# Softmax normalised ahead of the flips, and attention output by column strips, in an audio-tower kernel

## The edit

The exponentials of `ker1` are summed over the landmarks and divided by their sum by VectorE while the tokens are still on the partitions, ahead of the flips to k1T; the flips wait for that and are issued one step later (`k1Ta` and `k1Tb`). The attention output is then computed transposed: for each pair of heads the 32 columns of `res2` are the weights, the 236 tokens of k1T are streamed, and the result lands on 32 PSUM partitions, so that the four pairs fill 128 channels. The two columns of row sums in `res2`, the division by them, and the two flips of the attention output fall away; ScalarE copies the PSUM tile to `attT` in the step of the output, and the projection with the layer norm behind it is issued one step earlier.

```diff
-AT = {"o": (0, 2), "aT": (1, 3), "wo": (2, 4), "nT2": (5, 7), "gate": (6, 8),
+AT = {"o": (0, 2), "wo": (1, 3), "nT2": (5, 7), "gate": (6, 8),
...
-      "k3Ta": (16, 18), "k3Tb": (17, 19), "kv": (18, 20), "s1a": (19, 21), "s1b": (20, 22), "k1Ta": (21, 23),
-      "k1Tb": (22, 24)}
+      "k3Ta": (16, 18), "k3Tb": (17, 19), "kv": (18, 20), "s1a": (19, 21), "s1b": (20, 22), "k1Ta": (22, 24),
+      "k1Tb": (23, 25)}
...
-        res2 = sb("res", [PP, 2 * PR, PW + 2])
+        res2 = sb("res", [PP, 2 * PR, PW])
...
 # TensorE, back
-                    for n in range(2):
-                        for j in range(PR):
-                            at = (n * PR + j) * (PW + 2)
-                            m = mm(f[0:TT, at:at + PW + 2], k1T[t % 3][i][:, j, n * TT:n * TT + TT],
-                                   res2[:, i * PR + j, :], start=True, stop=True)
+                    for j in range(PR):
+                        m = mm(f[j * PW:j * PW + PW, 0:2 * TT], res2[:, i * PR + j, :], k1T[t % 3][i][:, j, :],
+                               start=True, stop=True)
                     m.then_inc(Z2["o_ps"][i], 1)
-                if r == AT["aT"][i]:
-                    pe.wait_ge(Z2["att_done"][i], done(t))
-                    token_flips(f, att[i], TT, Z2["aT_ps"][i])
...
 # TensorE, front
-                        pe.wait_ge(Z2["k1_exp"][i], done(t, 2, n))
+                        pe.wait_ge(Z2["k1_norm"][i], done(t, 2, n))
                         for j in range(PR):
                             m = nc.tensor.transpose(f[0:PP, j * TT:j * TT + TT], k3T[i][:, n, j, 0:PP],
                                                     ident[0:TT, 0:TT])
...
 # ScalarE, back
-                if r == AT["aT"][i]:
-                    act.wait_ge(Z2["aT_ps"][i], done(t))
+                if r == AT["o"][i]:
+                    act.wait_ge(Z2["o_ps"][i], done(t))
                     A(attT[i][:, :], f[:, 0:2 * TT], ACT.Copy).then_inc(Z2["aT_done"][i], 1)
...
 # VectorE, back
-                if r == AT["o"][i]:
-                    dve.wait_ge(Z2["o_ps"][i], done(t))
-                    o = f[0:TT, 0:2 * PR * (PW + 2)].rearrange("p (q w) -> p q w", w=PW + 2)
-                    link(V.reciprocal(inv1[i][:, :, :], o[:, :, PW:PW + 2]))
-                    V.tensor_tensor(att[i][:, :, :].rearrange("p t (j a x) -> p (t j) a x", j=PR, a=2),
-                                    o[:, :, 0:PW].rearrange("p q (a x) -> p q a x", a=2),
-                                    bc(inv1[i][:, :, :].unsqueeze(3), [TT, 2 * PR, 2, HD]), ALU.mult)\
-                        .then_inc(Z2["att_done"][i], 1)
...
 # VectorE, front, for the two halves n of an item's tokens: (n, at) of (s1a, s1b)
+                    if r == at + 2:
+                        e1, total = k1[i][:, n, :, 0:NL], sm1[i][:, n, :]
+                        dve.wait_ge(Z2["k1_exp"][i], done(t, 2, n))
+                        link(V.tensor_reduce(total, e1, AX.X, ALU.add))
+                        link(V.scalar_tensor_tensor(total, k1[i][:, n, :, NL - 1], float(MULT - 1), total, ALU.mult,
+                                                    ALU.add))
+                        link(V.reciprocal(total, total))
+                        V.tensor_tensor(e1, e1, columns(total, [TT, NH, NL]), ALU.mult).then_inc(Z2["k1_norm"][i], 1)
```

More of the change, by code:

```diff
@@ L132, in constants @@
     roots = np.stack([root, root / ZFINAL], 1).astype(np.float32)
-    sums = (half[:, None] == np.arange(2)[None, :]) * (root ** 2)[:, None]
     hmask = ((np.arange(H) // HD)[:, None] == np.arange(NH)[None, :]) / SEG
@@ L136, in constants @@
     return {"c_ident": ident, "c_blocks": blocks, "c_kmask": kmask, "c_roots": roots, "c_eyes": eyes,
-            "c_sums": sums.astype(np.float32), "c_hmask": hmask.astype(np.float32), "c_iota": iota}
+            "c_hmask": hmask.astype(np.float32), "c_iota": iota}
 def map_at(i, r):
@@ L174, in build @@
         roots = sb("roots", [PP, 2])
-        sums = sb("sums", [PP, 2])
         hmask = sb("hmask", [H, NH])
@@ L236, in build @@
         rsig = sb("rsig", [PP, 2 * PR])
-        inv1 = each("inv1", [TT, 2 * PR, 2])
+        sm1 = each("sm1", [TT, 2, NH])
         nrm2 = each("nrm2", [TT, 2, H])
-        att = nrm2
         attT = each("attT", [H, 2 * TT])
@@ L294, in build @@
                 "kmask_done", "s2_ps", "s2_sub", "k2_exp", "A_done", "s3_ps", "mx3_done", "k3_exp", "k3T_ps",
-                "k3T_done", "kv_ps", "z_kept", "s1_ps", "s1_sub", "k1_exp", "k1T_ps", "k1T_done", "o_ps", "att_done",
-                "aT_ps", "aT_done", "wo_ps", "hid2_done", "nT2_ps", "nT2_done", "gate_ps", "gate_sub")
+                "k3T_done", "kv_ps", "z_kept", "s1_ps", "s1_sub", "k1_exp", "k1T_ps", "k1T_done", "k1_norm", "o_ps", "aT_done", "wo_ps", "hid2_done", "nT2_ps", "nT2_done", "gate_ps", "gate_sub")
         Z = {n: sem(n) for n in names}
@@ L306, in build @@
         flip_in = sem("flip_in")
-        NTOK, NPOS, NFLIP, NLOAD = 3, 5, 2, 14
+        NTOK, NPOS, NFLIP, NLOAD = 3, 5, 2, 13
         ffn_in = sem("ffn_in")
@@ L354, in _ @@
             load(roots[:, :], d["c_roots"])
-            load(sums[:, :], d["c_sums"])
             load(iota[:, :], d["c_iota"])
@@ L905, in _ @@
                 P.memset(x[:, :, :], 0.0)
-            P.memset(res2[:, :, 0:PW], 0.0)
+            P.memset(res2[:, :, :], 0.0)
             P.memset(comb[:, :, :], 1.0)
@@ L1000, in _ @@
             V.tensor_copy(identb[:, :], ident[0:PP, 0:PP])
-            V.tensor_scalar(bqs[:, :], bqk[:, 0:1], HD ** -0.5, None, ALU.mult)
-            link(V.tensor_copy(res2[:, :, PW:PW + 2], bc(sums[:, :].unsqueeze(1), [PP, 2 * PR, 2])))
+            link(V.tensor_scalar(bqs[:, :], bqk[:, 0:1], HD ** -0.5, None, ALU.mult))
             V.memset(pad[:, :], 0.0).then_inc(dve_const, 1)
```

## What the kernel has to compute

```python
h = tok(x); y = layernorm(h)
q, k, v = heads(y @ wq.T + bq) * hd ** -0.5, heads(y @ wk.T + bk), heads(y @ wv.T + bv)
ker1 = softmax(q @ k_land.T)                 # tokens x landmarks
ker2_inv = pinv(softmax(q_land @ k_land.T))
kv = softmax(q_land @ k.T) @ v
h = h + (ker1 @ (ker2_inv @ kv)) @ wo.T + bo
h = h + moe(layernorm(h))
```

## The kernel as it stood

| | |
|---|---|
| time, median of 3 runs | 1703.41 us (1698.79 to 1708.68) |
| the profiled execution's own time / its span | 1715.09 us / 1713.1 us |
| TensorE matmuls / weight loads, busy | 1563.9 us (91%) / 1295.7 us (76%) |
| VectorE busy | 905.3 us (53%) |
| ScalarE busy | 550.6 us (32%) |
| GpSimd busy | 350.4 us (20%) |
| chain that ended last, by engine | PE 79%, DVE 14%, issue 4%, ACT 1%, POOL 1% |

### Its profile

The page is one execution under the profiler, slowest core; times in us unless marked ns, Lnnn a source line. Parts: engine busy times, 40 slices in busy tenths (PEclk is TensorE's granted clock), DMA queues, the critical chain, the costliest instruction groups (busy, mean ns, idle before and its releaser), DMA issues.

```text
span 1713.1 us, 77275 instructions
## 1 busy us (share of the span) xinstructions
PE 1563.9 (91%) x35904; PEld 1295.7 (76%) x35904; DVE 905.3 (53%) x2613; ACT 550.6 (32%) x1217; POOL 350.4 (20%) x385
## 2 busy tenths in 40 slices
PE   4898989989999999999999899999999999988877
PEld 3677777877878787887878787787968788776664
DVE  3354656464746656464655646474664646453420
ACT  0332424334251523324152333325142332412111
POOL 2020111212222121222212122222212222202012
PEclk7699999999999998999999999999999999989986
DMA  3000001010010101010010101001010101001101
GB/s 82 1 8 9 4 9 49 9 54 4 23 40 14 50 9 54 6 56 4 14 49 9 54 6 57 4 15 48 12 52 9 54 3 54 3 12 45 53 7 51
DMA packets 39418, 47.06 MB, mean 27 GB/s; under 512 B 5399, under 2 KB 39098, under 8 KB 39098
## 3 DMA queue, kind: packets, MB, share of 16 engines
q1 hardware_dynamic: 34904, 40.44, 7.4%
q10 hardware_dynamic: 4194, 1.68, 0.4%
HBM read 38.01 MB, written 4.09 MB: 25 GB/s over the span
## 4 chain that ended last, share of the span: by engine, by line
PE 79%; DVE 14%; issue 4%; SPq 1%; ACT 1%; POOL 1%; DMA 0%; POOLq 0%; DVEq 0%; ACTq 0%
PE psL L394 19%; PE psD L743 10%; PE psS L394 9%; PE psH L724 6%; PE psV L394 6%; DVE Mh L1020 4%; PE psF L621 4%; PE psF L693 4%; PE psF L584 3%; PE psF L662 3%; PE psF L704 2%; PE psF L673 2%; PE psF L682 2%; PE psF L638 2%; PE psS L500 1%
## 5 line engine op out<-in xcount | busy, mean ns | idle before, releaser
L394 PE MATMUL psS<-Mh 60*60 60x60 f32 x10752 | 506.7, 219 | 11.2 <-issue 6.8
L394 PEld LDWEIGHTS psS<-Mh 60*60 60x60 f32 x10752 | 460.5, 133 | 21.7 <-issue 9.0
L1020 DVE SCALAR_TENSOR_TENSOR Mh<-psS,diag 124x480 f32<-124x480 f32 x256 | 168.0, 656 | 379.2 <-PE psS L394 378.6
L956 POOL TENSOR_TENSOR h<-h,combB 128x472 f32<-128x472 f32 x128 | 151.9, 1187 | 615.8 <-ACT h L893 615.8
L394 PEld LDWEIGHTS psL<-Mh 60*60 60x60 f32 x5120 | 200.7, 134 | 64.1 <-issue 40.5
L394 PE MATMUL psL<-Mh 60*60 60x60 f32 x5120 | 225.4, 226 | 6.7 <-DVE Mh L1020 3.2
L1020 DVE SCALAR_TENSOR_TENSOR Mh<-psL,diag 124x480 f32<-124x480 f32 x192 | 125.4, 653 | 170.1 <-PE psL L394 170.1
L394 PEld LDWEIGHTS psL<-Mh,XZ 60*60 60x60 f32 x2560 | 120.2, 129 | 70.2 <-issue 37.2
L743 PE MATMUL psD<-ew,h 128*118 128x128 f32 x1152 | 169.4, 291 | 1.5 <-POOL h L956 1.5
L394 PE MATMUL psL<-Mh,XZ 60*60 60x60 f32 x2560 | 135.2, 229 | 27.5 <-DVE RW L1038 20.5
L743 PEld LDWEIGHTS psD<-ew,h 128*118 128x118 f32 x1152 | 145.5, 191 | 14.1 <-POOL h L956 2.5
(11 more groups left out here) (172 smaller groups left out, 2770.7 us busy)
## 6 DMA issues: line engine op xcount, KB each, us to landing
combB<-comb_rows SPq DMA_DIRECT2D x128, 236.0 KB, 5.2
xT<-in_xT SPq DMA_DIRECT2D x32, 62.5 KB, 2.2
xT<-in_xT SPq DMA_DIRECT2D x32, 62.2 KB, 2.4
out<-acc SPq DMA_DIRECT2D x32, 59.0 KB
out<-acc SPq DMA_DIRECT2D x32, 58.5 KB
ew<-in_ew ACTq DMA_DIRECT2D x2, 512.0 KB
wconv<-in_w SPq DMA_DIRECT2D x1, 512.0 KB, 4.6
w1c<-in_w SPq DMA_DIRECT2D x1, 256.0 KB, 5.2
```

The costliest lines, as they stand in the source:

```text
L394: last[n] = mm(dst[lane(h ^ cross), j, :], lhs[lane(h), j, :], rhs[lane(h), j, :], start=fresh, stop=fresh or (final and j == PR - 1))
L956: P.tensor_tensor(h1[x][:, :], h1[x][:, :], combB[:, x - 1, :], ALU.mult)\
L1020: return V.scalar_tensor_tensor(Mh2[t % 2][:, :, :], src, MAPS[i][0], diagonal(i), ALU.mult, ALU.add)
```

## A guess before measuring

TensorE was taken to bound the kernel: 3.7 us a slot saved, relief included, less 3.1 us of waits, net 0.6 us, times 16 slots 10 us, shaded to 5 us. Forecast 1698 us, range 1674 to 1720 us.

## On the chip

The kernel now needs 1.5% more time.

The changed kernel takes 1732.53 us (median; 1727.23 to 1733.30) against 1706.05 us for the kernel before in the same comparison: ratio 1.0153, 95% interval 1.0115 to 1.0191, so 26.5 us slower. Forecast were 1698 us and at most 1720 us.

The account below looks back on a forecast made before the run.

Parts of the forecast that it names:

- relief: Projection and its layer norm one step earlier, out of the VectorE stretch before TensorE's 0.89 us wait: 0.8 us credited.
- TensorE bounds the kernel, so what shortens it counts in full: A settled slot's chain of waits runs almost wholly over TensorE's matmuls; shortening them counts fully, and added waits count against.
- the 2.9 us a slot of the forecast: TensorE work saved on the attention output and the two flips behind it: 2.35 us and 0.55 us a slot.
- Four strips overlap and cost 0.5 us an item: Attention output: four 236-column matmuls on different parts of the array overlap, 0.5 us per item, not 1.6 us in turn.
- TensorE waits 3.1 us a slot for the normalisation: Four VectorE normalisations ahead of flips and score matmuls: TensorE waits about 0.5, 0.8, 0.4 and 1.4 us over four steps.
- The way to the other side that the forecast named: Attention output strips run in turn at 1.6 us: saving 1.5 against 3.1 us waits, 1729 us; slower by over 0.5%: 0.24.

## Looking back

### Why the forecast was wrong: a relief that did not come, and a slot's account without the waits and the clock that the change brings

A slot is the stretch of about 98 us in which each pair of items in flight moves on by one stage; 16 slots hold normalisations. The main cause of the slowdown is that the four normalisations a slot stand in steps in which VectorE had only short gaps, just ahead of TensorE's flips (the transposes of the exponentials) and score matmuls, so that TensorE waits for them. Taken out of the changed kernel they brought it from 1732.5 to 1673.2 us; issued two steps later, into VectorE's idle stretch, with the flips two steps behind them, all the work kept, to 1670.7 us, 1.9% under the kernel before.

Point by point:

- "TensorE bounds the kernel, so what shortens it counts in full" was half right. The strips (the output as four column strips) without the normalisation took 1673.2 us against 1703.5 us, a saving of 30 us. The work taken away was near the 2.9 us a slot of the forecast. By busy time it was 1563.9 - 1532.6 = 31 us, and some 8 us for the longer half-clock time (below), 2.5 us a slot. By the run of the strips alone it was 30 us, 12 us that came back as waits and 3 us more lost to the clock, 2.8 us a slot. What came back is the part that the forecast put at nothing: 0.5 us of a slot as a wait for ScalarE's copy of the flipped matrices and 0.27 us as a wait for a map, the operand that VectorE makes for the next chain matmul. The long output had covered both. That is 0.77 times 16, 12 us.
- "Four strips overlap and cost 0.5 us an item" was right: 0.61 us with the tail, against 1.84 and 1.75 us in the same view before. The Trainium skill, "TensorEngine Tiling (Array Packing)", Key Properties, says that tiles of the array load weights and multiply in parallel; the 0.61 us agree, since four matmuls of 236 columns in turn would take 1.6 us by the 0.81 us of one with 480.
- "TensorE waits 3.1 us a slot for the normalisation" was right in sum: 0.34, 0.57 and 1.98 us, 2.9 us a slot or 46 us. Forecast for the last was 1.4 us. It is longer because a GpSimd product holds VectorE's operation on 8 columns for 0.99 us in place of 0.17; with that product cut to 2 columns the wait was 1.16 us.
- "Moving the projection and its layer norm one step earlier frees 0.8 us of a 0.89 us wait" is the step that failed: the wait stayed at 0.81 us. The layer norm did leave the end of VectorE's stretch, but went in at its front. It waits for the projection, which TensorE issues behind a convolution, and so it runs from 637.0 to 638.4 us, right ahead of the map with which VectorE's unbroken run goes on to 643.9 us. TensorE had the matmuls of that map done at 637.99 us, and the map starts at 638.34 us, some 0.3 us late. Another 0.28 us comes from GpSimd: its bias addition beside the other layer norm of the run now falls on VectorE's square of 8 columns, which took 0.45 us in place of 0.17, ending at 643.25 us, 0.02 us behind it. That square took 0.17 us in all 16 instances of the kernel before and of the kernel with the normalisation alone, and 0.44 us in the median of every kernel with the projection moved. Together these are most of the 0.81 us. This is read from the traces; no run put the projection back alone. The credit that did not come was 13 us.
- The clock was not in the sum. After a wait of 1.98 us the granted clock was 0.50 (1.2 GHz): four flips took 1.02 us for 0.59, the product after them 1.79 us for 0.95, the next chain matmuls 1.40 us for 1.02, together 1.6 us. It fell behind nine of thirteen such waits, about 15 us. Part of that is chance, as the kernel before has half-clock stretches elsewhere; over the two profiled executions half-clock time was 135 and 152 us, worth 8 us. But the execution profiled before was one of its longer ones, with a span of 1713.1 us. Estimated from the mean granted clock of every run (one minus the clock, times the span), the kernel before lost 56 us in the median of 13 runs and the changed kernel 74 us in that of four: 18 us, 1.1 us a slot. The Trainium skill, "TensorE: Matmul & The Clock Gate", What's actually happening, says that a gate lets through fewer clock pulses according to how busy the array has been; the rows agree, with full clock ahead of the wait and half behind it.

Put together for a slot: 2.8 us of work saved, 2.9 us of waits for the normalisation, 0.77 us uncovered, 1.1 us of clock, no relief. That is 2.0 us, times 16 slots 32 us. Measured were 26.5 us in the one comparison and 29 us against the 13 runs from which the clock is taken, so the sum is an estimate, good to several us. The forecast's difference between saving and waits was right in sign without the relief (2.9 against 3.1 us, slightly slower); the credited relief turned it.

The way to the other side that the forecast named, strips one after another at 1729 us, comes near the measured time by accident: the strips overlap.

The normalisation alone, on the kernel before, cost 75 us by the medians, while on top of the strips it cost 59 us. The waits are the same 46 us in both. Most of the gap fits the clock, estimated as above: 82 us lost with the normalisation alone against 56 us before, 26 us more, and 74 us against 59 us with the strips alone, 15 us more. That makes 72 and 61 us. Why the clock fell more often in the one than in the other stays open.

### What to carry to other kernels

Read an engine's room from the steps in which the new work lands, not from its share of the span: VectorE at 53% had only short gaps where it was loaded, and 9 us of idle time two steps later that hid nearly all of it. When a long operation on the bounding engine is shortened, list the copies by other engines that it covered, for they become its next waits. Moving work out of the tail of an unbroken run frees nothing if its new place touches the front of the same run.

### What the runs showed of the hardware

A VectorE operation on 118x8 elements took 0.99 us in place of 0.17 while GpSimd ran a 1.18 us product of two SBUF tensors, and ended 0.03 us after it; with the product cut it was 0.17 us in all 64 instances. In the changed kernel it also went the other way: the GpSimd product that began at 604.46 us, 0.21 us after VectorE's multiplication of two SBUF tensors, took 1.49 us in place of 1.18. Sums over one SBUF input were not held up: the reduction of 480 columns stayed between 641 and 654 ns in the same kernel, though one in each slot runs into a product. The Trainium skill, "SBUF — State Buffer", Who interferes with whom and Summary: rules for kernel authors, says that a VectorE instruction with two SBUF inputs contends with a GpSimd instruction that reads SBUF and that the later one is blocked in full; the 0.99 us agree.

Of thirteen waits of TensorE of 1.98 us between 300 and 1510 us, nine were followed by half clock; of thirteen waits of 1.16 us between 300 and 1500 us with the product cut, none was.
